# Two graph blocks on one core: maxima in pairs, and a new split of the transposed tiles between VectorE and ScalarE

### What is the reference?

```python
q = (x1 @ Wq).reshape(B, N, H, hd).transpose(0, 2, 1, 3)
k = (x1 @ Wk).reshape(B, N, H, hd).transpose(0, 2, 1, 3)
v = (x1 @ Wv).reshape(B, N, H, hd).transpose(0, 2, 1, 3)
scores = jnp.einsum('bhnd,bhmd->bhnm', q, k) / np.sqrt(hd)
scores = jnp.where(adjacency[None, None] > 0, scores, -1e9)
attn = jax.nn.softmax(scores, axis=-1)
o = jnp.einsum('bhnm,bhmd->bhnd', attn, v)
```

### What does the change do?

VectorE now takes the maxima of both units of a pair at the even unit, before any side work. The list of low halves that ScalarE copies is gone: ScalarE copies both halves of each even unit, and VectorE both halves of each odd unit, through a new `evac_hi` on VectorE.

```diff
-LO_BY_SCALAR = (1, 9, 12, 14, 23, 25, 26, 27, 28, 29, 30, 31)
...
 ScalarE, body
                     aside(0, u)
                     if bk != 0 or u >= 2:
-                        if late(0, u, 2)[1] in LO_BY_SCALAR:
+                        if u % 2 == 0:
                             evac_lo(*late(bt, u, 2))
-                        evac_hi(*late(bt, u, 2))
+                            evac_hi(*late(bt, u, 2))
...
 ScalarE, end
-            for u in (UNITS - 2, UNITS - 1):
-                if u in LO_BY_SCALAR:
-                    evac_lo(B - 1, u)
-                evac_hi(B - 1, u)
+            evac_lo(B - 1, UNITS - 2)
+            evac_hi(B - 1, UNITS - 2)
...
 VectorE
+            def evac_hi(bt, u):
+                q, i, h = u // QU, u % QU // H, u % H
+                dve.wait_ge(thi_ready, bt * UNITS + u + 1)
+                nc.vector.tensor_copy(pt[:, q % 2, HT:T, h, P * i:P * (i + 1)],
+                                      banks[:, BANK_T + 1, :].rearrange("p (t n) -> p t n", t=HT)).then_inc(pthi_done, 1)
...
                 for u in range(UNITS):
-                    low_unit(bt, u)
+                    if u % 2 == 0:
+                        low_unit(bt, u)
+                        low_unit(bt, u + 1)
                     aside(0, u)
-                    if (bk != 0 or u >= 2) and late(0, u, 2)[1] not in LO_BY_SCALAR:
+                    if (bk != 0 or u >= 2) and u % 2 == 1:
                         evac_lo(*late(bt, u, 2))
+                        evac_hi(*late(bt, u, 2))
                     aside(1, u)
...
-            for u in (UNITS - 2, UNITS - 1):
-                if u not in LO_BY_SCALAR:
-                    evac_lo(B - 1, u)
+            evac_lo(B - 1, UNITS - 1)
+            evac_hi(B - 1, UNITS - 1)
```

### What does the profiler show before the change?

The page is one execution under the profiler, slowest core; times in us unless marked ns, Lnnn a source line. Parts: engine busy times, 40 slices in busy tenths (PEclk is TensorE's granted clock), DMA queues, the critical chain, the costliest instruction groups (busy, mean ns, idle before and its releaser), DMA issues.

```text
span 1380.0 us, 28320 instructions
## 1 busy us (share of the span) xinstructions
PE 1173.2 (85%) x10162; PEld 763.8 (55%) x10162; DVE 885.4 (64%) x2074; ACT 826.5 (60%) x1468; POOL 406.7 (29%) x404
## 2 busy tenths in 40 slices
PE   4699999999984888899899798888889889988853
PEld 2455555555662555665566475565566557554532
DVE  5776767767743575676776567667666667666632
ACT  3444554445412658668758757957766885785731
POOL 3333333333320210342332232323234223222121
PEclk9899999999996999999999999999999999999976
DMA  6001101110002002002002101200200210210011
GB/s 191 16 1 32 31 0 30 30 30 18 14 16 69 2 16 54 2 16 67 19 2 70 34 1 47 55 2 28 75 2 1 70 32 2 54 32 1 17 31 31
DMA packets 65231, 42.84 MB, mean 31 GB/s; under 512 B 2256, under 2 KB 62032, under 8 KB 65104
## 3 DMA queue, kind: packets, MB, share of 16 engines
q1 hardware_dynamic: 65104, 41.17, 10.8%
HBM read 22.28 MB, written 12.58 MB: 25 GB/s over the span
## 4 chain that ended last, share of the span: by engine, by line
PE 40%; ACT 12%; DVE 8%; issue 6%; POOL 2%; DMA 0%; DVEq 0%; ACTq 0%; SPq 0%; POOLq 0%
PE banks L1661 10%; PE banks L1650 7%; PE banks L383 6%; PE banks L1676 5%; ACT prob L1431 4%; PE banks L371 3%; DVE prob L1563 3%; PE banks L1634 3%; PE banks L1626 2%; PE banks L415 2%; PE banks L364 2%; ACT h1x L268 1%; ACT pt L1452 1%; ACT pt L1441 1%; ACT hid L1426 1%
## 5 line engine op out<-in xcount | busy, mean ns | idle before, releaser
L1563 DVE CUSTOM_DVE_ANT_0 prob<-banks,off 128x1024 f32<-128x1024 f32 x256 | 310.3, 1218 | 191.8 <-PE banks L1650 188.9
L1431 ACT ACTIVATE prob<-prob,ntop 128x1024 f32<-128x1024 f32 x256 | 294.4, 1150 | 27.9 <-DVE ntop L1563 20.7
L1661 PE MATMUL banks<-ident,prob 128*128 128x128 f32 x2048 | 278.7, 280 | 30.1 <-ACT pt L1441 22.8
L1661 PEld LDWEIGHTS banks<-ident,prob 128*128 128x128 f32 x2048 | 230.0, 143 | 129.2 <-issue 93.9
L1452 ACT ACTIVATE pt<-banks 128x512 f32<-128x512 f32 x256 | 153.2, 598 | 83.9 <-PE banks L1661 82.1
L1650 PE MATMUL banks<-qk 32*128 32x512 f32 x512 | 148.8, 658 | 42.1 <-DVE ntop L1563 28.1
L1650 PE MATMUL banks<-kswap,qswap 32*128 32x512 f32 x512 | 148.8, 658 | 0.0
L760 ACT ACTIVATE prob<-banks,nmax 128x1024 f32<-128x1024 f32 x64 | 71.3, 1113 | 122.9 <-DVE nmax L882 122.8
L1068 PE MATMUL banks<-hT 128*128 128x512 f32 x256 | 127.1, 620 | 6.3 <-ACT prob L760 4.8
L1572 DVE COPY pt<-banks 128x512 f32<-128x512 f32 x160 | 109.7, 686 | 30.7 <-PE banks L1661 30.6
L1676 PE MATMUL banks<-pt,vrow 128*32 128x256 f32 x2048 | 125.9, 387 | 0.7 <-issue 0.7
(11 more groups left out here) (152 smaller groups left out, 1716.2 us busy)
## 6 DMA issues: line engine op xcount, KB each, us to landing
xin<-in_x SPq DMA_DIRECT2D x8, 512.0 KB, 4.5
pt<-in_adj SPq DMA_DIRECT2D x8, 512.0 KB, 10.5
after_block<-xn SPq DMA_DIRECT2D x8, 512.0 KB, 3.5
h1x<-after_block SPq DMA_DIRECT2D x8, 512.0 KB, 4.1
x_of_two_batches<-h1x SPq DMA_DIRECT2D x8, 512.0 KB, 3.2
qswap<-qk SPq DMA_DIRECT2D x16, 256.0 KB, 3.4
hid<-x_of_two_batches SPq DMA_DIRECT2D x8, 512.0 KB, 5.5
hid<-after_block SPq DMA_DIRECT2D x8, 512.0 KB, 4.0
```

Of the source, the lines that this page charges most:

```text
L1431: nc.scalar.activation(prob[:, u % SLOTS, :], prob[:, u % SLOTS, :], ACT.Exp, bias=ntop[:, u:u + 1], scale=-1.0, accum_out=den[:, par, u:u ...
L1563: nc.vector.tensor_tensor_reduce(prob[:, u % SLOTS, :], scores[u % 2], off[:, u // H, :], 1.0, 3.0e38, ALU.add, ALU.min, ntop[:, u:u + 1]) ...
L1661: ins = nc.tensor.transpose(banks[:, BANK_T + half, P * q:P * (q + 1)], prob[:, u % SLOTS, P * t:P * (t + 1)], ident[:, :])
```

### How fast was the old version?

| | |
|---|---|
| median of 3 runs | 1382.7 us (1378.22 to 1384.51) |
| the profiled execution | 1381.81 us, span 1380.0 us |
| TensorE matmul busy | 1173.2 us (85%) |
| VectorE busy | 885.4 us (64%) |
| ScalarE busy | 826.5 us (60%) |
| GpSimd busy | 406.7 us (29%) |

### Did it help?

The edit saved 1.0% of the run time.

The changed kernel takes 1368.28 us (median of 4 runs, 1366.76 to 1368.7) against 1382.6 us before: ratio 0.9899, 95% interval 0.9874 to 0.9924. It is 1.0% faster, 14.3 us. The profiled execution has a span of 1366.7 us, 13.3 us less than before.

A forecast was written before the change was run, and what follows sets the result against it. TensorE was taken to bound the second block, busy 90.32 of 100 us in a middle stretch. Terms of -15 us (scores' waits), -11 and +13 us (transposes' waits) summed to -13 us, so 1370 us, range 1350 to 1388.

The forecast's parts named there:

- No matmul is added or removed, and only idle time can be won: Second block: matmuls stay the same, so only TensorE's idle time caused by evacuations and maxima can be won.
- Both engines stay under TensorE, so 66 us more on VectorE and 58 us less on ScalarE are off the path: Over eight batches 96 halves move; VectorE gains 66 us, ScalarE loses 58 us, both staying under TensorE.
- Maxima first takes 15 us from the scores' waits: Score matmuls wait 20.1 us for a pair's second maximum; taking both maxima first removes 15 us.
- 4.0 us of VectorE's work fit into the 4.4 us of a pair without side work: Pairs without side work: VectorE's two maxima and two copies, 4.0 us, stay under the 4.4 us such a pair takes.
- Transposes get back 11 us and lose 13 us: Transposes' waits for ScalarE: 11 us away through odd units moved to VectorE, 13 us back through even units.
- The 13 us: Units 4, 6, 20 and 22: both halves in sequence on ScalarE, 4 units x 8 batches at about 0.4 us.
- The 11 us: Transposes' 18.9 us of waits for ScalarE's low half, times 7/12, as seven of twelve ScalarE units go to VectorE.
- the forecast -13: Whole kernel: the sum of -15, -11 and +13 us, a forecast change of -13 us, so 1370 us.
- Odd units' high halves behind VectorE's side work could cost 25 us: Strongest way to slower: a third of 128 pairs wait 0.6 us each, about 1395 us; slower by over 0.5%, chance 0.19.

### Why the total was right and its terms were not

The prediction was 1370 us, range 1350 to 1388, faster with chance 0.63. Measured were 1368.28 us, 1.0% faster. The frame held; the sum came out by terms that missed in both directions.

**The main cause.** The gain is shorter waits of TensorE for VectorE and ScalarE, and it needs both parts of the change. A unit is one head of one tile of 128 query rows; TensorE transposes its result, and the copies are those of the low and the high half of the transposed tile out of PSUM. With both maxima of a pair taken first and the copies divided as before, the kernel took 1402.67 us, 1.55% slower. With the copies divided anew and the maxima left where they were it took 1382.87 us, no difference. Together they are 14.3 us faster than before. The reason is one queue: VectorE runs its list in order. If the maxima go first, a low copy of an even unit stands behind two of them (2 x 1.2 us) while TensorE needs it for the next transposes; those waits, from 540 us to the end of the attention, went from 1.7 to 34.2 us. If only the copies are divided anew, the second maximum stays behind the side work, and the scores wait 28.7 instead of 20.6 us. With the even units' copies on ScalarE and the maxima first, both waits are short: 12.0 us for all copies, where it was 23.3, and 12.6 us for the maxima, where it was 20.6. With the high copies all left on ScalarE as well, so that of the division only the low halves were new, the kernel was just as fast (1364.91 us): it is the even units' low copies that have to leave VectorE.

**"No matmul is added or removed, and only idle time can be won": right that matmuls stay, wrong that only idle time counts.** TensorE was busy 90.32 of 100 us in the middle before and 90.16 after. But its busy time isn't fixed: of the 11.0 us by which the attention ends earlier, 8.7 us are less idle time and 2.3 us shorter matmuls, at a higher granted clock. With the order alone, the time from unit 13 of batch 0 to the end of the attention grew by 14.95 us (up to unit 13 of batch 6) + 5.79 us (from there on) = 20.7 us, and 10.31 + 2.89 = 13.2 us of that is matmul time at a lower granted clock (0.97 instead of 0.99 and 0.95 instead of 0.96), only 7.5 us is more idle time. This split is that of one pair of traces; the lower clock itself stands in all four runs of that kernel.

**"Both engines stay under TensorE, so 66 us more on VectorE and 58 us less on ScalarE are off the path": right, the sizes a little high.** VectorE's busy time rose by 57.5 us (885.4 to 942.9) and ScalarE's fell by 51.3 (826.5 to 775.2), and the kernel gained. With all high halves put back on ScalarE it took 1364.91 us, ratio to before 0.9882 (0.9848 to 0.9916) against 0.9899: which engine does these copies made no clear difference.

**"Maxima first takes 15 us from the scores' waits": mis-sized.** The waits fell by 8.0 us, from 20.6 to 12.6 us. The long ones that the prediction looked at, 1.58 us at unit 10 and 0.48 us at unit 8 of each batch, did vanish. New ones, 0.3 to 0.8 us each, came at units 0, 4 and 20, since VectorE now does two copies (2 x 0.68 us) between two pairs of maxima: with the high copies put back on ScalarE the scores waited only 2.8 us. The check that 4.0 us of VectorE's work fit into the 4.4 us of a pair without side work was too narrow: TensorE, freed of its other waits, now takes that pair in 3.98 us (1098.16 to 1102.14) and then waits 0.41 us for the maximum. With the order alone the scores' waits vanish, and the kernel is slower. The prediction priced the order as if it could be added to the rest; it did not ask which copy would stand behind both maxima.

**"Transposes get back 11 us and lose 13 us": failed, it was a gain of 11.3 us.** Neither term holds. The 13 us were to come at units 4, 6, 20 and 22, where both halves of an even unit now follow each other on ScalarE; at the transposes behind these units the trace has three waits of 0.24 to 0.34 us in all eight batches, 0.8 us together. The 11 us were the 18.9 us scaled by the share of odd units, 7 of 12. But by unit the waits were mostly behind even ones: 14.6 of the 21.6 us stood at units 29 and 31, 1.04 us each, for the low copies of units 28 and 30, which stay on ScalarE. They shrank all the same, to at most 0.34 us each. Units 25 to 31 had both halves on ScalarE, and there an exponential and its sum (1.15 + 0.19 us) stood with two copies (2 x 0.60 us) in every unit. With every second unit on VectorE, ScalarE comes to the even units' copies earlier. The division alone shows that this part does it: the transposes' waits for ScalarE fell from 21.6 to 7.8 us in that kernel.

**A new wait was not seen.** ScalarE now copies two halves of each even unit ahead of the side work. Turning the next batch's h1 (a side step) waited 11.2 us for ScalarE's side copy instead of 4.7: 6.5 us given back. -8.0, -11.3 and +6.5 make -12.8 us, beside the forecast -13; that they agree is luck in the terms. It isn't the whole account either: other waits grew, so that TensorE's idle time fell by 8.7 us, and 2.3 us in the attention and 2.3 us behind it came with the clock.

**"Odd units' high halves behind VectorE's side work could cost 25 us": did not happen.** Transposes wait 4.6 us in all for VectorE's low copies and never for its high ones. Putting those high halves back on ScalarE gave no clear difference.

**Where in time.** The forecast spread the waits over eight batches. In the stretch from unit 13 of batch 6 to the end of the attention, where in the last batch no next one is prepared, the gain is 6.8 us, and it repeats: with the old form there this stretch took 167.74 and 168.34 us in two traces, with the new form 160.94 and 161.54. In the six periods from unit 13 of batch 0 to unit 13 of batch 6 it is 3.3 us in one pair of traces, but a second trace with the new form there took 668.68 us, more than the 667.07 us before: idle time fell by 2.5 to 4.5 us in every pairing, and the clock moved by more than that. The times of many runs say the same with less doubt: with the change in the last batch only the kernel took 1374.45 us, 0.6% faster; with it in all others only, 1377.1 us, 0.28% faster. In the full periods the new h1 wait of 6.5 us eats part of the gain; that it is what makes them poor is argued and wasn't tried by itself. Of the profile's 13.3 us, 2.3 us lie behind the attention at another granted clock; the last matmuls came at full clock too in a kernel whose last batch was unchanged, so these 2.3 us stay unassigned.

### What carries over to other kernels?

Before an operation is moved forward in an engine's list, look at what is pushed back by it, and who needs that: here the same reordering costs 1.55% with one division of the copies and gives 1.2% with the other (ratio 1.0019 without it, 0.9899 with it). When two engines share small copies, alternate them by unit: where seven units in a row had everything on one engine, TensorE waited 1.04 us at units 29 and 31, the third and the first from the end, while the engine totals looked balanced. Don't scale a total of waits by a share of units before looking at which units wait. Price a new wait of TensorE at more than its length where the trace shows a lower granted clock behind such waits. And where a few microseconds are to be placed in a trace, take a second trace of the same code: here the clock alone moved six batches by 6.4 us.

### What did the runs show of the hardware?

TensorE's clock made two thirds of the loss of the kernel with the maxima moved and the copies left, in the traces compared. Around a stretch with 0.88 us of matmuls in 3 us the granted clock fell to 0.50, the lower of the two levels (1.2 of 2.4 GHz), for 6.8 us, and eight transposes took 1.94 instead of 1.07 us. The Trainium skill, page "TensorE: Matmul & The Clock Gate", section "What's actually happening", describes the clock as gated between 1.2 and 2.4 GHz by how busy the array has been; the trace agrees, with 0.50 from 848.0 us on, behind the idle time, and 1.00 ahead of it.

The same copy of 128x512 from PSUM to SBUF took 685 ns on VectorE and 594 ns on ScalarE, so each copy moved to VectorE costs 0.09 us more engine time. The Trainium skill, page "VectorE: DVE Perf Modes", section "The TRN2 errata — SBUF-src ops pay a fixed extra latency per instruction", gives for PSUM to SBUF a fixed number of cycles plus the elements divided by a mode factor. With a factor of one I estimate from it (120 + 512) / 0.96 = 658 ns and (172 + 512) / 1.2 = 570 ns; both measured times lie 4% above it.
